# A decoder of six linear-attention layers and three post-norm blocks: loads, residual, epsilon, layer order and fills laid anew

## What was changed

The arrays are laid out on the host by partition, so that each load reads one contiguous stretch per partition. x and the columns of constants come in one load (`own`), the four weights of a layer lie together (`w_layer`), with one load for layer 0, one for layer 1 and one for the rest; b_out is loaded as 6 x 128 instead of broadcast to 128 partitions, and centred on VectorE. x stays in its PSUM bank through all layers: each layer adds the bias, by a matmul of a one-row selector (`pick`) with b_outc, and the outcome; the transpose of xn goes to another bank. Epsilon enters as a third triple of the moments (0, 0, 128 eps) that the aggregation reads, in all norms, and veps goes. In the layers the copy qw goes from ScalarE to VectorE, w_scaled and mix follow the keys on ScalarE, and rq comes ahead of rk. The fill in every half step goes; fills are half as wide (256 columns), with 24 at the start (7 of 512 before), some in the first two half steps, and sixteen around the first self-attention scores.

```diff
+    m.own = sb("own", [P, B * P + NCOLS])
+    m.w_layer = sb("w_layer", [P, DEPTH, 4 * P])
-    m.b_out = sb("b_out", [P, DEPTH, P])
+    m.b_out = sb("b_out", [DEPTH, P])
+    m.pick = sb("pick", [DEPTH, DEPTH, P])
-    m.x_stats = two("x_stats", [P, 6])
+    m.x_stats = two("x_stats", [P, 9])
...
-    sp.dma_start(m.xin[:, :, :], a.x.rearrange("b n d -> n b d")).then_inc(s.x_in, 16)
-    sp.dma_start(m.w_out[:, :, :], a.w_out.rearrange("l d c -> d l c")).then_inc(s.w_out_in, 16)
-    sp.dma_start(m.b_out[:, :, :], a.b_out.rearrange("r (a d) -> a r d", a=1).to_broadcast([P, DEPTH, P])).then_inc(s.b_out_in, 16)
-    sp.dma_start(m.w_qkv[:, 1:, :], a.w_qkv[1:].rearrange("l d c -> d l c")).then_inc(s.w_qkv_in, 16)
+    sp.dma_start(m.own[:, :], a.own).then_inc(s.own_in, 16)
+    sp.dma_start(m.w_layer[:, 1, :], a.w_layer[:, 1, :]).then_inc(s.w_second_in, 16)
+    sp.dma_start(m.w_layer[:, 2:, :], a.w_layer[:, 2:, :]).then_inc(s.w_layers_in, 16)
...
-    act.dma_start(m.w_qkv[:, 0, :], a.w_qkv[0]).then_inc(s.w_qkv_first_in, 16)
-    act.dma_start(m.col[:, :], a.cols).then_inc(s.cols_in, 16)
+    act.dma_start(m.w_layer[:, 0, :], a.w_layer[:, 0, :]).then_inc(s.w_first_in, 16)
+    act.dma_start(m.b_out[:, :], a.b_out).then_inc(s.b_out_in, 16)
...
     def moments(b, l):
-        dve.bn_stats(m.x_stats[b][:, :], m.banks[b][:, 0, 0:P + 2]).then_inc(s.x_stats_done[b], 1)
+        dve.bn_stats(m.x_stats[b][:, 0:6], tile(b, 0)).then_inc(s.x_stats_done[b], 1)
...
-    def biased(b, l):
-        dve.wait_ge(s.b_outc_set, l + 1)
-        dve.tensor_tensor(m.x_bias[b][:, 0:P], tile(b, 0), m.b_outc[:, l, :], ALU.add).then_inc(s.x_bias_ready[b], 1)
+    def centred_bias():
+        dve.wait_ge(s.b_out_in, 16)
+        dve.bn_stats(m.b_stats[:, :], m.b_out[:, :]).then_inc(s.b_moments, 1)
+        dve.wait_ge(s.b_moments, 1)
+        dve.bn_aggr(m.b_mean[:, :], m.b_stats[:, :]).then_inc(s.b_moments, 1)
+        dve.wait_ge(s.b_moments, 2)
+        dve.tensor_scalar(m.b_outc[:, :], m.b_out[:, :], m.b_mean[:, 0:1], None, ALU.subtract).then_inc(s.b_outc_set, 1)
...
-        if 0 < first[1] < DEPTH:
-            biased(*first)
         if second:
-            keys_reciprocal(*second)
             values(*second)
-            queries_reciprocal(*second)
...
+        if second:
+            queries_reciprocal(*second)
+            keys_reciprocal(*second)
         if first[1]:
             norm(*first)
         if first[1] < DEPTH:
             features(*first)
+        if second:
+            weighted_queries(*second)
+        if k == 0:
+            centred_bias()
...
     def norm_moments(b, n, src):
-        dve.tensor_scalar(m.veps[b][:, :], m.mv[b][:, 1:2], EPS, None, ALU.add).then_inc(s.moments[b], 1)
...
     def keep_warm(b, bank, count):
-            pe.matmul(m.banks[b][:, bank, :], m.fill[:, 0:P], m.fill[:, :], start=True, stop=True)
+            pe.matmul(m.banks[b][:, bank, 2 * P:], m.fill[:, 0:P], m.fill[:, 0:2 * P], start=True, stop=True)
...
-    keep_warm(1, 1, START_FILLS)
+    keep_warm(1, 1, 24)
...
     def residual(b, l):
-        pe.matmul(m.banks[b][:, 0, 0:P + 2], m.ident[:, :], m.x_bias[b][:, :], start=True, stop=False, skip_group_check=True)
-        if l == DEPTH - 1:
-            pe.matmul(tile(b, 0), m.ident[:, :], m.x_first[b][:, :], start=False, stop=False, skip_group_check=True)
+        if l in (0, DEPTH - 1):
+            pe.matmul(tile(b, 0), m.ident[:, :], m.x_first[b][:, :], start=l == 0, stop=False, skip_group_check=True)
+        pe.matmul(tile(b, 0), m.pick[:, l, :], m.b_outc[:, :], start=False, stop=False, skip_group_check=True)
...
         if second:
             keys(*second)
-            residual(*second)
         context(*first)
-        keep_warm(first[0], 1, STACK_FILLS)
         if second:
+            residual(*second)
             mix(*second)
...
+        if k == 0:
+            keep_warm(first[0], 3, 2)
         if second:
             queries(*second)
         if k == 0:
-            keep_warm(1, 1, EARLY_FILLS)
+            keep_warm(first[0], 3, 4)
+        if k == 1:
+            keep_warm(first[0], 3, 3)
+            keep_warm(first[0], 3, 1)
...
     def attention(b, t):
+        if before < SELF:
+            keep_warm(1, 3, 4)
+            keep_warm(1, 3, 4)
+            keep_warm(1, 3, 4)
...
-    keep_warm(1, 1, ENTRY_FILLS)
+    keep_warm(1, 3, 2)
     score_bases(0, SELF)
     scores(0, SELF)
+    keep_warm(1, 3, 4)
```

More of the change, by code:

```diff
@@ L261, in gpsimd_program @@
                        pattern=[[0, HS], [-1, P]], channel_multiplier=1).then_inc(s.mask_set, 1)
+    pool.memset(m.pick[:, :, :], 0.0).then_inc(s.pick_set, 1)
+    pool.wait_ge(s.pick_set, 1)
+    pool.affine_select(out=m.pick[:, :, :], in_=m.pick[:, :, :], compare_op=ALU.not_equal, fill=1.0, base=0,
+                       pattern=[[-1, DEPTH], [0, P]], channel_multiplier=1).then_inc(s.pick_set, 1)
     pool.wait_ge(s.half_set, 1)
@@ L267, in power, with scaled_weights @@
         pool.tensor_tensor(m.rstd[b][:, :], m.var[b][:, 1:2], m.minus_half[:, :], ALU.pow).then_inc(s.rstd_done[b], 1)
+    def scaled_weights(b, l):
+        pool.wait_ge(s.rq_ready[b], l + 1)
+        pool.wait_ge(s.w_outc_set, l + 1)
+        pool.tensor_tensor(m.w_scaled[b][:, :], m.w_outc[:, l, :], m.rq[b][:, 0:1].to_broadcast([P, P]), ALU.mult)\
+            .then_inc(s.w_scaled_ready[b], 1)
     def centred_weights(l):
         pool.wait_ge(s.w_center, l + 1)
-        pool.tensor_tensor(m.w_outc[:, l, :], m.w_out[:, l, :], m.center[:, 0, l:l + 1].to_broadcast([P, P]), ALU.add)\
+        pool.tensor_tensor(m.w_outc[:, l, :], m.w_out[:, l, :], m.center[:, l:l + 1].to_broadcast([P, P]), ALU.add)\
             .then_inc(s.w_outc_set, 1)
[L275 to L278, removed]
     def value_columns(t, b):
@@ L304, in gpsimd_program @@
     centred_weights(0)
[L305 to L310, removed]
     for k, first, second in half_steps():
+        if k % 2 and k // 2 + 1 < DEPTH:
+            centred_weights(k // 2 + 1)
         if first[1]:
             power(*first)
-        layer = k // 2 + 1
-        if layer < DEPTH:
-            (centred_weights if k % 2 else centred_bias)(layer)
         if k < 4:
             value_columns(k // 2, k % 2)
-        if k == 4:
-            pool.wait_ge(s.cols_in, 16)
-            pool.tensor_scalar(m.bq_scaled[:, :], m.col[:, C_BQ:C_BQ + 2], SCALE, None, ALU.mult).then_inc(s.bq_scaled_set, 1)
         for b in range(B):
@@ L340, in power2 @@
     def power2(b, n):
-        pool.wait_ge(s.moments[b], 3 * n + 3)
-        pool.tensor_tensor(m.rstd2[b][:, :], m.veps[b][:, :], m.minus_half[:, :], ALU.pow).then_inc(s.rstd2_done[b], 1)
+        pool.wait_ge(s.moments[b], 2 * n + 2)
+        pool.tensor_tensor(m.rstd2[b][:, :], m.mv[b][:, 1:2], m.minus_half[:, :], ALU.pow).then_inc(s.rstd2_done[b], 1)
     def rebase(b, t):
@@ L391, in vector_program @@
         dve.bn_aggr(m.mv[b][:, :], m.x_stats[b][:, :]).then_inc(s.x_aggr_done, 1)
-    for b in range(B):
-        dve.wait_ge(s.x_aggr_done, b + 1)
-        dve.tensor_scalar(m.veps[b][:, :], m.mv[b][:, 1:2], EPS, None, ALU.add).then_inc(s.veps_done, 1)
     def moments(b, l):
@@ L446, in values, with keys, scaled_weights, weighted_queries @@
         dve.tensor_copy(m.vT[b][:, :], tile(b, 3)).then_inc(s.vT_ready[b], 1)
+    def keys(b, l):
+        dve.wait_ge(s.TK_done[b], l + 1)
+        dve.tensor_copy(m.ekT[b][:, :], tile(b, 1)).then_inc(s.ekT_ready[b], 1)
+    def scaled_weights(b, l):
+        dve.wait_ge(s.rq_ready[b], l + 1)
+        dve.wait_ge(s.w_outc_set, l + 1)
+        dve.tensor_scalar(m.w_scaled[b][:, :], m.w_outc[:, l, :], m.rq[b][:, :], None, ALU.mult).then_inc(s.w_scaled_ready[b], 1)
+    def weighted_queries(b, l):
+        dve.wait_ge(s.QW_done[b], l + 1)
+        dve.tensor_copy(m.qw[b][:, :], tile(b, 2)).then_inc(s.qw_ready[b], 1)
+    def mix(b, l):
+        dve.wait_ge(s.mix_done[b], l + 1)
+        dve.wait_ge(s.rk_ready[b], l + 1)
+        dve.tensor_scalar(m.mix[b][:, :], tile(b, 3), m.rk[b][:, :], None, ALU.mult).then_inc(s.mix_ready[b], 1)
     def project_keys(b):
@@ L455, in vector_program @@
     norm(1, 0)
-    dve.wait_ge(s.cols_in, 16)
-    features(0, 0)
-    for k, first, second in half_steps()[1:]:
+    for k, first, second in half_steps():
         if second:
@@ L530, in forward_moments @@
         norm_moments(b, n, tile(b, 1))
+        dve.wait_ge(s.moments[b], 2 * n + 2)
         dve.scalar_tensor_tensor(m.scaled[b][:, :], tile(b, 1), m.mv[b][:, 0:1], m.row[:, 3 * f + R_FG, :], ALU.subtract, ALU.mult)\
@@ L620, in keys, with values, features @@
         act.activation(m.ekT[b][:, :], tile(b, 1), ACT.Copy).then_inc(s.ekT_ready[b], 1)
+    def values(b, l):
+        act.wait_ge(s.V_done[b], l + 1)
+        act.activation(m.vT[b][:, :], tile(b, 3), ACT.Copy).then_inc(s.vT_ready[b], 1)
+    def features(b, l):
+        act.wait_ge(s.T_done[b], l + 1)
```

(55 more changed lines are left out.)

137 lines of the change are left out of this document (69 added, 68 removed).

## What the kernel has to compute

```python
x = layernorm(x + L0_attn(x)); x = layernorm(x + xattn(ctx, x)); x = layernorm(x + ffn(x))
def L0_attn(x):                      # six layers
    for l in range(6):
        h = layernorm(x) * gamma[l] + beta[l]
        q, k, v = split(h @ w_qkv[l])
        q = softmax(q, axis=1)       # over tokens
        k = softmax(k, axis=2)       # over features
        context = einsum('bic,bjc->bij', k, v)
        x = x + einsum('bic,bij->bjc', q, context) @ w_out[l] + b_out[l]
    return x
def xattn(enc, x):
    x = layer_norm(mha(x, x, causal) + x)      # 16 heads of 8
    y = layer_norm(mha(x, enc) + x)
    return layer_norm(relu(y @ w1 + b1) @ w2 + b2 + y)
def ffn(t):                          # the routing weights are set to 1 for expert 0, 0 for the others
    return layer_norm(t + relu(t @ w1[0] + b1[0]) @ w2[0] + b2[0])
```

## The kernel as it stood

| | us |
|---|---|
| time, median of 3 (115.11 to 116.84) | 116.19 |
| the profiled execution's own time | 115.56 |
| its span on the slowest core (cores 110.6 to 113.8) | 113.8 |
| TensorE matmul busy | 83.8 |
| VectorE / ScalarE / GpSimd busy | 61.0 / 64.2 / 36.4 |

### One profiled run, no edit

The page is one execution under the profiler, slowest core; times in us unless marked ns, Lnnn a source line. Parts: engine busy times, 40 slices in busy tenths (PEclk is TensorE's granted clock), DMA queues, the critical chain, the costliest instruction groups (busy, mean ns, idle before and its releaser), DMA issues.

```text
span 113.8 us, 1925 instructions; the slowest of 8 cores (110.6 to 113.8 us)
## 1 busy us (share of the span) xinstructions
PE 83.8 (74%) x602; PEld 60.0 (53%) x602; DVE 61.0 (54%) x219; ACT 64.2 (56%) x236; POOL 36.4 (32%) x94
## 2 busy tenths in 40 slices
PE   5645599988888889888838987787787768298800
PEld 2114487666667666766217735445545647295700
DVE  0332136666666676763383538738738706535571
ACT  3102656888677886665069619939939670162400
POOL 7071724432124554342700000401401301634521
PEclk9999999999999999999995899999999999999995
DMA  1999999500000000000000000000000000000001
GB/s 11 264 178 304 229 226 276 164 20 3 6 0 0 0 0 0 0 6 0 0 0 0 3 6 0 0 0 3 0 6 0 0 0 0 0 0 6 0 0 46
DMA packets 5210, 4.99 MB, mean 44 GB/s; under 512 B 336, under 2 KB 4688, under 8 KB 5200
## 3 DMA queue, kind: packets, MB, share of 16 engines
q1 hardware_dynamic: 4912, 4.65, 16.1%
q10 hardware_dynamic: 288, 0.21, 0.6%
HBM read 4.73 MB, written 0.13 MB: 43 GB/s over the span
## 4 chain that ended last, share of the span: by engine, by line
PE 48%; DVE 18%; ACT 13%; DMA 9%; issue 6%; POOL 3%; SPq 1%; POOLq 1%
PE psum L774 16%; DMA b_out<-in_b_out 9%; PE psum L771 8%; ACT prob L704 5%; ACT ek L612 4%; DVE hT L425 4%; PE psum L915 4%; POOL rstd L343 3%; PE psum L779 3%; PE psum L921 3%; PE psum L934 3%; PE psum L813 3%; DVE nkmax L430 3%; DVE negmax L494 2%; PE psum L978 2%
## 5 line engine op out<-in xcount | busy, mean ns | idle before, releaser
L704 ACT ACTIVATE prob<-psum,negmax 128x128 f32<-128x128 f32 x64 | 17.4, 410 | 8.7 <-DVE negmax L494 8.7
L343 POOL TENSOR_TENSOR rstd<-veps,minus_half 128x1 f32<-128x1 f32 x12 | 6.7, 558 | 39.9 <-DVE veps L486 39.9
L494 DVE TENSOR_REDUCE negmax<-psum 128x4 f32<-128x512 f32 x16 | 10.4, 683 | 9.5 <-PE psum L915 9.5
L267 POOL TENSOR_TENSOR rstd<-var,minus_half 128x1 f32<-128x1 f32 x12 | 6.6, 551 | 24.5 <-DVE var L405 24.5
L779 PE MATMUL psum<-fill 128*128 128x512 bf16 x32 | 12.4, 474 | 1.2 <-DVE fill L384 1.2
L921 PE MATMUL psum<-ident,prob 128*128 128x128 f32 x64 | 10.9, 296 | 2.6 <-ACT prob L704 2.3
L921 PEld LDWEIGHTS psum<-ident,prob 128*128 128x128 f32 x64 | 8.0, 153 | 4.5 <-ACT prob L704 4.4
L774 PE MATMUL psum<-w_qkv,hT 128*128 128x128 f32 x24 | 6.5, 355 | 3.5 <-DVE hT L425 3.4
L425 DVE TENSOR_SCALAR hT<-psum,col 128x128 f32<-128x128 f32 x12 | 4.9, 410 | 7.3 <-PE psum L771 6.3
L774 PE MATMUL psum<-hT,w_qkv 128*128 128x128 f32 x48 | 8.2, 299 | 0.0
L612 ACT ACTIVATE ek<-psum,nkmax 128x128 f32<-128x128 f32 x12 | 4.4, 366 | 6.7 <-DVE nkmax L430 6.7
(11 more groups left out here) (126 smaller groups left out, 206.7 us busy)
## 6 DMA issues: line engine op xcount, KB each, us to landing
w<-in_w SPq DMA_DIRECT2D x2, 512.0 KB, 12.2
w_qkv<-in_w_qkv SPq DMA_DIRECT2D x1, 960.0 KB, 11.8
row<-in_rows SPq DMA_DIRECT2D x1, 896.0 KB, 15.8
w_att<-in_w_att SPq DMA_DIRECT2D x1, 512.0 KB, 15.6
w_out<-in_w_out SPq DMA_DIRECT2D x1, 384.0 KB, 7.3
b_out<-in_b_out SPq DMA_DIRECT2D x1, 384.0 KB, 9.9
w_qkv<-in_w_qkv ACTq DMA_DIRECT2D x1, 192.0 KB, 3.8
xin<-in_x SPq DMA_DIRECT2D x1, 128.0 KB, 4.0
```

The costliest lines, as they stand in the source:

```text
L267: pool.tensor_tensor(m.rstd[b][:, :], m.var[b][:, 1:2], m.minus_half[:, :], ALU.pow).then_inc(s.rstd_done[b], 1)
L343: pool.tensor_tensor(m.rstd2[b][:, :], m.veps[b][:, :], m.minus_half[:, :], ALU.pow).then_inc(s.rstd2_done[b], 1)
L494: dve.tensor_reduce(m.negmax[b][:, HS * r:HS * r + HS], m.banks[b][:, r, :].rearrange("p (j n) -> p j n", j=HS), AX.X, ALU.max, negate=Tru ...
L704: last = act.activation(m.prob[b][:, h, :], m.banks[b][:, r, P * j:P * j + P], ACT.Exp, bias=m.negmax[b][:, h:h + 1])
```

## Timing with the edit

The kernel now needs 4.8% less time.

The changed kernel takes 110.84 us, median of 6 executions (109.43 to 112.77), beside 115.65 us (114.20 to 116.84) for the kernel before: a ratio of 0.952, 95% interval 0.945 to 0.959. It is faster, by about 5 us.

What follows compares the result with a forecast made beforehand. The prediction took a load to bound the opening, a loop between engines the six layers, softmax and norm chains the blocks. Terms 3.7 + 1.0 + 1.8 + 1.2 = 7.7 us, so 116.2 becomes 108.5 us, range 106.0 to 111.5.

Steps and rivals of the forecast that it cites:

- four terms: Gains summed in the forecast: opening's load 3.7 us, opening's clock 1.0, norms 1.8, entry of attention 1.2.
- The opening: Up to the second hT, 3.7 us from no longer awaiting b_out; next half step, about 1.0 us from early fills.
- The steady half step: In the layers' later half steps, nothing gained: the loop through F, moments, power and xn stays.
- The norms: Eight norms behind the layers: dropping the epsilon add saves about 0.22 us each, 1.8 us in all.
- The entry of attention: Around the first attention scores, sixteen short fills keep TensorE's clock up, worth about 1.2 us.
- The rival: Layers: without half-step fills the clock falls, eleven half steps cost 11.3 us, ending at 119.8 us; chance of slower 0.03.

## Afterwards

### Why the prediction was right and where it was wrong

It forecast 108.5 us (106.0 to 111.5) and a clear gain; the kernel took 110.84. The direction and the range held. Of the four terms one held in size, the others did not, and that the sum stayed in the range is in part luck: 0.6 to 0.7 us won by a new order on ScalarE, which was not forecast, stand against 0.7 us lost in the half steps and 0.8 us at the end, which were not either.

The main cause of the shorter time: an opening in which TensorE's clock comes up before the first layer and stays up, on seven cores of eight in the profiled execution. The dense fills and the earlier loads (with the bias centring off ScalarE) make it together; it is 3.4 of the 4.6 us that the median core won. The time is that of the slowest core, and there neither does it alone. With the fills alone on the kernel before it took 114.4 us, 0.6% less than the kernel before; with everything but the fills 116.4 us (113.6 to 122.8), no gain; with both 110.8. On the median core each of the two does win by itself (hT is the transposed, normed x that a layer's projections read; the third hT in the profiled execution, spans as means over all executions, in us):

| kernel | third hT, median core | span of the median core | span of the slowest core |
|---|---|---|---|
| before | 17.34 | 111.6 | 113.4 |
| the fills alone | 15.67 | 110.8 | 112.9 |
| everything but the fills | 15.44 | 109.2 | 115.5 |
| the change | 13.93 | 107.0 | 109.2 |

Up to the third hT the two add up there (1.7 and 1.9 us, 3.4 with both). What either alone leaves is late cores: without the fills half steps of some 4.5 us in place of 3.3, on one core for more than three layers, and with the fills but the old loads three cores of eight on which the clock fell behind a wait of 3 us for b_out. Which cores fall is not explained: one that waited 2.87 us kept its clock, one that waited 2.96 us lost it.

- The opening, 3.7 us for the load and 1.0 us for the clock (4.7 in all). Measured on the median core: the second hT, forecast near 11.3 us, came at 10.56, but the kernel before had it at 13.45 and not at 15.0, which makes 2.9 us; the next half step went from 4.07 to 3.37 us, 0.7 us; 3.6 in all. The step was mis-sized because it was read from the slowest core alone, where b_out landed 9.9 us after its issue; over the eight cores it was 6.9 to 9.9. The reason was off as well: with a wait for the same 384 KB broadcast put back in the changed kernel, the first exponential came only 0.15 us later, as the broadcast now lands 6.8 us after its issue, with less ahead of it. The first exponential came 2.2 us earlier with the change, and 2.3 with everything but the fills, so the fills have no part in that; how it divides between the loads ahead and the bias centring taken from ScalarE (0.6 us on one core) was not isolated. That the load of x then governs is seen on the slowest core of the profiled execution, where it landed 6.4 us after its issue (3.9 on a middle core).
- The steady half step, forecast unchanged: it grew from 3.26 to 3.34 us, 0.73 us over nine. "The dropped fill and residual copy only lengthen waits" overlooked what came in their place, a matmul on 6 rows. With the bias padded to 128 rows 0.29 us of it returned, and 0.25 us ahead of the third hT. That kernel took 108.74 us, but the rest of its 2.1 us is not shown to come from the padding. The other 0.44 us stay in the chain through F, moments, power and xn of that kernel: statistics start 1.25 us behind hT in place of 1.21, and from the start of the aggregation to the power it is 0.265 us in place of 0.25 (the aggregation over nine values takes 186 ns, over six 172). That part is read from the traces, not tested.
- The norms, 1.8 us: a norm saves 0.17 to 0.18 us, not 0.22, and in the attention blocks nearly half of it was given back, since the change also puts VectorE's copy of xT behind a probT copy. Between two yn 8.50 became 8.40; with that order put back it was 8.32. The end won 0.72 us (13.75 to 13.03) on the cores that kept the clock.
- The entry of attention, 1.2 us for a clock that stays up: 1.23 measured on the median core, and with the fills alone on the kernel before 13.34 became 12.27 us too. The size held, the reason only in part: with the fills at the entry taken back from the changed kernel, five cores of eight still needed 12.1 us and three 12.9 to 13.3. There the fills hold the clock on some cores; what else in the change holds it on the others is not shown.
- Not in the sum: with ScalarE's last probT put back ahead of the hidden activations, and VectorE's order put back as well, the third to the fourth yn took 9.07 us in place of 8.45, so the new order on ScalarE won 0.6 to 0.7 us. And at the end the clock fell on six cores of eight in place of three, for 1.5 to 2.1 us each; with the fills alone on the kernel before it was six as well. In the other kernels built from the changed one it was three to eight, so one execution of each does not show that the change makes it fall more often. Nor does the work ahead of it tell which cores fall: TensorE was busy for 0.74 of 3 us on one that fell and for 0.79 on one that did not.
- The rival, a clock that falls because the half-step fill is gone, did not come true in the changed kernel: from the third hT on its half steps run at the upper level on all cores. Half steps at the lower level did come in the kernel without the fills of the change. The half-step fill would not have prevented it: put back in place of the opening's fills, it left the kernel at 116.35 us, with 5.8 to 8.3 us from the first exponential to the third hT (5.4 in the changed kernel), and cost 1.5 us in the later half steps.

### What to carry to other kernels

Fills and loads are one decision: fill until the first real work arrives, and make sure that no later wait undoes it; try each with the other, since either alone may show nothing on the slowest core. Read every core, not the slowest alone, when the time is that of the slowest. When a matmul replaces a copy, look at what follows it: a short contraction can cost more than a full one, and zeros may be cheaper.

### What the runs showed of the hardware that was not expected

A bias matmul on 6 rows, which the trace shows as two, held up the next one: it starts 0.25 us behind its last input, and 0.05 us when the bias has 128 rows (0.41 against 0.30 us from start to start), and the mean duration of the two is 321 ns against 275. And with the fills of the change taken back, a core that entered the layers at the lower clock stayed there for some 28 us (hT from 13.50 to 41.92 us) while TensorE was busy for 9.77 of the 10 us from 23 to 33, with matmuls of 421 ns that take 275 at the upper level: a busy TensorE in the profile's sense did not bring the clock up there. Where it fell, cores with nearly the same idle time ahead differed: at the end of the changed kernel one with 0.74 of 3 us busy fell to 0.57, and one with 0.79 kept 1.00.
